# An attention and feed-forward block: keys placed ahead of the first exponential, feed-forward products reordered around the last context, two last tiles scaled and stored by ScalarE

### What is the reference?

```python
def attn(x):                                   # x: (8, 256, 128)
    q, k, v = split(x @ w_qkv.T + b_qkv, 3)    # 16 heads of 8
    scores = q @ k.T / sqrt(8) + sliding_mask(256)   # |i - j| <= 8
    return (softmax(scores) @ v) @ w_out.T + b_out

def compose(logits, A, B):                     # 32 parts of rank 64, top-k of 32 keeps all
    vals, idx = top_k(logits, 32)
    return einsum('k,kir,kro->io', softmax(vals), A[idx], B[idx])

def ffn(x):
    W1 = compose(fc1_logits, fc1_A, fc1_B)     # 128 x 512
    W2 = compose(fc2_logits, fc2_A, fc2_B)     # 512 x 128
    return gelu(x @ W1) @ W2

x = layernorm(x + attn(x))
x = layernorm(x + ffn(x))
```

### What was edited?

In ScalarE's loop over blocks the keys are placed before the first half's exponential instead of after it. At the end of the last block TensorE's fourth product of group 0, `ff_in(0, 3)`, goes ahead of the first half of the last context, and the first product of group 1, `ff_in(1, 0)`, behind the transposes of the second weight matrix; ScalarE copies that matrix before the transposed x1 of block 5. In the last group ScalarE scales tiles 0 and 1 as `zz * rstd + (-mean * rstd)` and stores them by its own DMA queue; GpSimd adds the epsilon for tiles 0 to 2.

```diff
@@ tensor: the last block
             ff_in(0, 0)
             ff_in(0, 1)
             ff_in(0, 2)
+            ff_in(0, 3)
             attend(b, 0)
             project_out(b - 1)
-            ff_in(0, 3)
-            ff_in(1, 0)
             attend(b, 1)
             turn_x1(b - 2)
             pe.wait_ge(w2t_copied, 1)
             for i in range(FI):
                 mm = pe.transpose(w2_ps[:, i * D:(i + 1) * D], w2t[:, i * P:(i + 1) * P], ident[:, :])
             mm.then_inc(w2_ready, 1)
+            ff_in(1, 0)
             ff_in(1, 1)
             project_out(b)
@@ scalar: the loop over blocks
                 if b + 2 < B:
                     place_q(b + 2)
-                if b == -1:
-                    place_k(1)
+                    place_k(b + 2)
                 exponentials(b + 1, 0)
-                if 0 <= b < B - 2:
-                    place_k(b + 2)
                 if b >= 2:
                     copy_x1T(b - 2)
@@ scalar: behind the loop
             gelu(0, 3)
-            copy_x1T(B - 3)
             act.wait_ge(w2_ready, 1)
             act.activation(w2[:, :, :].rearrange("p i d -> p (i d)"), w2_ps, ACT.Copy).then_inc(w2_copied, 1)
+            copy_x1T(B - 3)
             copy_x1T(B - 2)
@@ scalar: at its end
+            g = GROUPS - 1
+            n = g % 2
+            tiles = LAST[0]
+            a, e = tiles[0], tiles[-1] + 1
+            act.wait_ge(stored[n], 16 * (g // 2))
+            for t in tiles:
+                act.wait_ge(mv2_made, GT * g + t + 1)
+                act.activation(neg_mean[:, t:t + 1], mv2[:, n, t, 0:1], ACT.Copy, scale=-1.0).then_inc(mean_negated, 1)
+            act.wait_ge(rstd2_made, g + 1)
+            for t in tiles:
+                act.wait_ge(mean_negated, t + 1)
+                act.activation(shift2[:, t:t + 1], neg_mean[:, t:t + 1], ACT.Identity,
+                               scale=rstd2[:, n, t:t + 1]).then_inc(shift2_made, 1)
+            for t in tiles:
+                act.wait_ge(shift2_made, t + 1)
+                act.activation(yo[:, n, t, :], zz[:, n, t, :], ACT.Identity, bias=shift2[:, t:t + 1],
+                               scale=rstd2[:, n, t:t + 1]).then_inc(yo_last, 1)
+            act.wait_ge(yo_last, len(tiles))
+            act.dma_start(out_v[:, g * GT + a:g * GT + e, :], yo[:, n, a:e, :]).then_inc(stored[n], 16)
@@ sync: the last stores
-            for tiles in LAST:
+            for tiles in LAST[1:]:
                 a, e = tiles[0], tiles[-1] + 1
-                sp.wait_ge(yo_made, GT * (g - 1) + e)
+                sp.wait_ge(yo_made, GT * (g - 1) + e - len(LAST[0]))
@@ vector: the last group
-                add_eps(g, tiles[0], tiles[-1] + 1)
+                if tiles[-1] == GT - 1:
+                    add_eps(g, tiles[0], tiles[-1] + 1)
             dve.wait_ge(stored[g % 2], 16 * (g // 2))
             for k, tiles in enumerate(LAST):
-                dve.wait_ge(rstd2_made, g + k + 1)
-                for t in tiles:
-                    scale_tile(g, t)
+                if k > 0:
+                    dve.wait_ge(rstd2_made, g + k + 1)
+                    for t in tiles:
+                        scale_tile(g, t)
@@ gpsimd: the last group
-            for k, tiles in enumerate(LAST):
-                pool.wait_ge(var2_eps, g + k + 1)
+            n = g % 2
+            for k, tiles in enumerate(LAST[:-1]):
+                c = slice(tiles[0], tiles[-1] + 1)
+                pool.wait_ge(mv2_made, GT * g + tiles[-1] + 1)
+                pool.tensor_tensor(veps2[:, n, c], mv2[:, n, c, 1], epsc[:, c], ALU.add).then_inc(last_eps, 1)
+                pool.wait_ge(last_eps, k + 1)
                 power(g, tiles[0], tiles[-1] + 1)
+            pool.wait_ge(var2_eps, g + 1)
+            power(g, GT - 1, GT)
```

More of the change, by code:

```diff
@@ L131, in block_kernel @@
         rstd2 = sb("rstd2", [P, 2, GT])
+        neg_mean = sb("neg_mean", [P, GT])
+        shift2 = sb("shift2", [P, GT])
         yo = sb("yo", [P, 2, GT, D])
@@ L243, in block_kernel @@
         var2_eps = sem("var2_eps")
+        last_eps = sem("last_eps")
         rstd2_made = sem("rstd2_made")
         yo_made = sem("yo_made")
+        mean_negated = sem("mean_negated")
+        shift2_made = sem("shift2_made")
+        yo_last = sem("yo_last")
         yo_centred = sem("yo_centred")
```

### What does the profiler show before the change?

How to read it: one execution, slowest core, us unless ns; L and a number is a source line. 1 busy time by engine, 2 the same in 40 slices (tenths; PEclk the granted TensorE clock), 3 DMA queues, 4 the chain that set the end, 5 groups by cost and what they waited for, 6 DMA issues and landing times.

```text
span 113.5 us, 4053 instructions
## 1 busy us (share of the span) xinstructions
PE 106.2 (94%) x1674; PEld 77.3 (68%) x1674; DVE 85.8 (76%) x203; ACT 74.5 (66%) x138; POOL 61.9 (55%) x100
## 2 busy tenths in 40 slices
PE   5999999999999999899999999999989999999930
PEld 2677574586576478478558747768758999898920
DVE  2395999939997998996999699999547277537491
ACT  4179957839599889897989789448973180806200
POOL 8862263232499599569939939922551721301960
PEclk9999999999999999999999999999999999999997
DMA  2899989876897897970000000000000000220033
GB/s 70 263 309 355 303 258 308 247 263 196 237 318 217 270 286 211 313 255 9 0 6 0 6 0 0 6 0 6 0 6 0 0 3 28 70 79 14 0 92 92
DMA packets 10673, 14.46 MB, mean 127 GB/s; under 512 B 1056, under 2 KB 6560, under 8 KB 10656
## 3 DMA queue, kind: packets, MB, share of 16 engines
q1 hardware_dynamic: 10368, 13.88, 39.0%
q10 hardware_dynamic: 288, 0.33, 0.8%
HBM read 13.16 MB, written 1.05 MB: 125 GB/s over the span
## 4 chain that ended last, share of the span: by engine, by line
PE 43%; DMA 25%; DVE 12%; ACT 12%; issue 4%; POOL 1%; POOLq 1%; ACTq 0%
DMA parts<-in_weights 22%; PE ps L442 9%; ACT vx L571 5%; PE ps L356 5%; PE ps L381 3%; PE ps L424 3%; DVE top L695 3%; DMA xT<-in_x_t 3%; PE ps L435 3%; PE ps L436 2%; PE ps L437 2%; PE ps L403 2%; PE ps L416 2%; PE ps L393 2%; PE ps L337 2%
## 5 line engine op out<-in xcount | busy, mean ns | idle before, releaser
L424 PE MATMUL ps<-parts 128*128 128x512 f32 x44 | 23.2, 623 | 0.0
L571 ACT ACTIVATE vx<-v_sb 32x512 f32<-32x512 f32 x32 | 21.3, 665 | 1.8 <-DVE v_sb L658 1.1
L695 DVE TENSOR_REDUCE top<-ps 128x16 f32<-128x768 f32 x16 | 15.2, 947 | 6.3 <-PE ps L356 6.3
L862 POOL TENSOR_TENSOR widl<-parts,widh 128x512 fp32r<-128x512 f32 x10 | 12.9, 1286 | 8.3 <-ACT widh L586 8.3
L558 ACT ACTIVATE qx<-ps,bqm,small_sb 128x256 f32<-128x256 f32 x28 | 13.5, 564 | 4.9 <-PE ps L356 4.7
L855 POOL TENSOR_TENSOR parts<-parts,wcol 128x256 f32<-128x256 f32 x16 | 9.6, 616 | 12.4 <-DMA parts<-in_weights 11.2
L697 DVE TENSOR_TENSOR pr<-ps,top 128x768 f32<-128x768 f32 x16 | 15.3, 957 | 0.6
L381 PEld LDWEIGHTS ps<-vx,pT 128*32 128x32 f32 x768 | 9.7, 111 | 8.8 <-issue 8.5
L578 ACT ACTIVATE pr<-pr 128x768 f32<-128x768 f32 x16 | 13.4, 842 | 3.2 <-DVE pr L697 3.2
L356 PEld LDWEIGHTS ps<-kx,qx 32*128 32x128 f32 x512 | 15.4, 187 | 0.0
L703 DVE STREAM_TRANSPOSE pT<-pr 128x768 f32<-128x768 f32 x16 | 15.0, 942 | 0.2 <-ACT pr L578 0.2
(11 more groups left out here) (94 smaller groups left out, 188.1 us busy)
## 6 DMA issues: line engine op xcount, KB each, us to landing
parts<-in_weights SPq DMA_DIRECT2D x32, 320.0 KB, 4.1
xr<-in_x SPq DMA_DIRECT2D x8, 128.0 KB, 3.8
xT<-in_x_t SPq DMA_DIRECT2D x7, 128.0 KB, 4.6
out<-yo SPq DMA_DIRECT2D x3, 256.0 KB, 2.3
v_masks_sb<-in_v_masks SPq DMA_DIRECT2D x1, 200.0 KB, 3.5
late_sb<-in_late ACTq DMA_DIRECT2D x1, 192.0 KB, 3.5
xT<-in_x_t ACTq DMA_DIRECT2D x1, 128.0 KB, 3.2
wqkT<-in_w_qk_t SPq DMA_DIRECT2D x1, 128.0 KB, 3.1
```

The lines of the kernel that those rows point to most:

```text
L424: mm = pe.matmul(w_ps, parts[:, c % RING, 0:D], parts[:, c % RING, D:], start=start, stop=stop, skip_group_check=True)
L571: act.activation(vx[r, b % 2, :, :, :, u, 0:HD].rearrange("p i w j d -> p (i w) j d"), v_sb[r, :, :].rearrange("p m (j d) -> p m j d", j=N ...
L695: dve.tensor_reduce(t3, s4, AX.X, ALU.max).then_inc(max_found, 1)
L862: pool.tensor_tensor(widl[:, n, :], parts[:, c % RING, D:], widh[:, n, :], ALU.subtract).then_inc(wide_low, 1)
```

### What were the times without the change?

| | |
|---|---|
| median of 3 runs | 116.05 us (115.71 to 116.28) |
| profiled execution, its own time | 115.32 us |
| its span in the profile | 113.5 us |
| TensorE (PE) busy | 106.2 us (94%) |
| VectorE (DVE) busy | 85.8 us (76%) |
| ScalarE (ACT) busy | 74.5 us (66%) |
| GpSimd (POOL) busy | 61.9 us (55%) |
| mean granted TensorE clock | 0.993 |

### What did the forecast say?

The prediction took hand-offs between engines, not transfers, to bound the kernel where the change acts: 116.05 - 0.8 (keys) - 0.7 (products) - 0.05 (tail) = 114.5 us, range 113.7 to 115.6.

### Did it help?

The kernel now needs 2.9% less time.

| | before | changed |
|---|---|---|
| median | 115.88 us (115.71 to 116.28, 4 runs) | 112.56 us (112.09 to 113.11, 4 runs) |
| ratio, 95% interval | | 0.9711 (0.9646 to 0.9776) |
| profiled execution, its own time | 115.32 us | 112.09 us |
| span in the profile | 113.5 us | 110.3 us |

The kernel is 3.3 us faster, where 1.55 were forecast. All three parts contribute, and each more than forecast.

A forecast was written before the change was run, and what follows sets the result against it.

The forecast's parts named there:

- Keys first: ScalarE placing keys before the exponential: removes TensorE's waits before the transposes of x1, saving about 0.8 us.
- two stalls: TensorE's waits before the transposes of x1 in two blocks after block 3, 0.35 and 0.13 us, both removed.
- 0.4 of an exponential's 0.77 us: Block 3: perhaps 0.4 us of the 0.77 us exponential ahead of the keys is saved; ScalarE must still do both.
- Later exponentials as the way to end slower: Exponentials hold VectorE's transposes in about five blocks, 0.4 us each, first gain lost: 117.35 us; chance of slower 0.04.
- VectorE's stretch: From 63.46 us the chain of waits runs through VectorE; the keys' saving of 0.8 us lies all ahead of it.
- Products: End of the last block, TensorE's moved feed-forward products: about 0.9 us comes free, 0.7 counted.
- two idle gaps: TensorE idle 0.54 us before the context and 0.93 us before the second group's first product, held by the gelu.
- The discount: Products: 0.7 counted of about 0.9 us, because the last x1 tile then arrives barely in time.
- Tail: Last group: VectorE sheds two scalings and two small additions, but GpSimd's last power, 0.75 us, stays; 0.05 us counted.
- GpSimd's additions: Last group: the additions join GpSimd's queue with the last power, 0.75 us, leaving a saving of 0.05 us.

### Why was the prediction right in direction and wrong in size?

The main cause of the measured 3.3 us is that TensorE no longer waits for ScalarE from the first transposes of x1 (38 us into the span) to the first product with the second feed-forward matrix (87 us before, 84 after): first for the keys, then for the gelu. In the profiles, of the 3.20 us by which the spans differ, 1.40 lie between the scores of block 3 and those of block 7, where the keys were waited for, and 1.25 in the last block (from TensorE's transposes of x1 of block 4 to that first product), where the gelu was. Placing the keys ahead of the exponential, done alone, took the kernel from 115.41 to 113.71 us (ratio 0.9838, 0.9801 to 0.9875). Moving the products, done alone, took it to 114.26 (0.9887, 0.984 to 0.9933); the new tail alone to 114.93 (0.9953, 0.9926 to 0.9981). The product of the three ratios is 0.968, beside 0.971 measured for all (0.9646 to 0.9776): within the intervals the parts add up. The prediction named these waits and saw that they go; it had 0.8 + 0.7 + 0.05 us where the parts alone gave 1.70, 1.15 and 0.48.

- **Keys first, forecast 0.8 us: the mechanism was right, the size was half.** The prediction added two stalls that the chain calls "issue" (0.35 and 0.13 us) and 0.4 of an exponential's 0.77 us, and counted nothing behind 63.46 us, where the chain runs through VectorE. The step that failed is this sum. Where it has 0.4, 0.35, 0.13 and nothing, the scores of blocks 3 to 7 came 0.27, 0.52, 0.29 and 0.32 us closer together. The transposes behind a stall also had their weight load in the open, 0.41 us instead of 0.22. Behind 63 us the transposes waited for their keys as well (their load began at 66.72 us, after 0.93 us of idle), and the scores of blocks 6 and 7 came 8.62 us apart before and 8.30 after. And the first of these stretches is not a fixed number: with the keys behind the exponential it took 9.45, 9.99 and 10.37 us in three kernels' profiles, in which ScalarE had waited 1.21, 1.85 and 2.21 us for weights; with all keys ahead, 9.15 to 9.18 in four, with waits of up to 1.62 us. The forecast rested on the shortest of the three. With the keys ahead only in the four blocks in which x1 is transposed, the kernel took 114.07 us against 115.64, and the last three of these stretches were as short as with all keys ahead, so the gain is in those blocks.
- **Later exponentials as the way to end slower.** The prediction's rival, that they hold VectorE's transposes by 0.4 us in each of about five blocks, did not come about: VectorE's idle time in front of its transposes of the exponentials is 0.5 us in the whole changed kernel and was 0.2 before.
- **VectorE's stretch was real, but it did not hold TensorE there.** VectorE started the maxima of block 7 8.62 us after those of block 6, and 8.56 after the change. By then it was 1.16 us earlier than in the kernel before, where TensorE was 1.42 earlier. VectorE's last transposed values go to ScalarE, which places them and then takes the gelu, so with only the keys moved the last block became 0.21 us longer. Moving the products took TensorE out of that dependence: with early keys the move is worth 11.91 - 10.45 = 1.46 us in the last block, without them 1.20.

In the kernel before, the chain of waits shows that dependence (values, second weight matrix, table load, gelu, product):

```profile
79.78 0.70 ACT vx L571
...
80.50 0.60 ACT w2t L633
...
81.12 1.28 ACT L598
...
82.42 0.61 ACT hT L598
...
83.16 0.47 PE ps L435
```

- **Products, forecast 0.9 us free and 0.7 counted.** The prediction took about 0.9 us out of two idle gaps, 0.54 us before the context and 0.93 us before the second group's first product, and 0.2 off because x1's last tile would come barely in time. The step that failed was to let each move fill its own gap, and the 0.2; alone the two moves gave 1.15 us, behind the earlier keys 1.46 in the last block. The gaps are not alike. With all else changed and the first product of group 1 back in its old place the last block took 11.94 us, as if nothing had been moved (11.91): the time that the fourth product saved was waited out at the gelu. With only the fourth product put back it took 10.91. So behind the earlier keys the move of the waiting product is worth 1.0 us by itself, the move ahead of the context 0.46 more, and only after the other. The order of ScalarE's two copies changed in every kernel that moved a product and was not tried alone. With the fourth product put back the copied matrix was ready 0.69 us before it was used, so the 1.0 us does not hang on that order. In the whole change it was ready at 83.79 us and used from 84.01, and the copy now behind it takes 0.43 us, so up to about 0.2 of the 0.46 us may be the order's (an estimate from these rows). The moved product also fills the wait of the last output projection, whose weight load idled 0.41 us before. The discount was wrong as well: the last tile of x1 was ready at 88.04 us and its transposes began at 89.31.
- **Tail, forecast 0.05 us, measured 0.48 alone.** The step that failed was to let GpSimd's additions eat what VectorE saves. From the start of VectorE's sum for tile 1 to VectorE's last addition it is 2.66 us instead of 2.80, from there to the end of the last power 0.79 instead of 0.98, and the span ends 2.1 to 2.2 us after the last scaling where it was 2.3 to 2.4. SyncE now issues two stores in 0.91 us instead of three in 1.38; the store by ScalarE's queue is issued at 107.64, before the last scaling.

Left open: why the last power takes less (0.75 us before, about 0.60 after). VectorE runs four scalings in that stretch before the change and two after; whether the two engines hinder each other there was not tried. It was not tried either how much of the store's 0.2 us is the shorter queue.

### What carries over to other kernels?

A stall in the chain was only part of what a wait cost here (0.35 of 0.52 us): add the weight load that is not hidden behind it, look for the same wait where the chain runs through another engine, and ask how the wait grows when the stage ahead (here the weights) comes late in another execution. Where an engine does two things in a row, put first the one that another engine waits for at once, even if the other is longer. A gap that is filled ahead of a later wait for the same slow chain is only moved to that wait: take the instruction that waits out of the way first, and fill gaps after that.

### What did the runs show of the hardware?

In these traces a weight load whose matmul waits for a semaphore stayed behind that wait. In the kernel before, the keys were placed at 47.70 and 57.18 us; the load of the transposes that wait for them began at 47.77 and 57.25, after 1.15 and 0.93 us of idle, and its matmul 0.03 us later. Where the keys had been placed early, at 55.60 us in the changed kernel, the load began at 55.75, 0.43 us ahead of its matmul at 56.18, while other matmuls ran. The Trainium skill, "TensorE: Matmul & The Clock Gate", section "Step-by-step: what each phase is for", says that TensorE pulls weight loads ahead of matmuls in flight where the row groups do not conflict or the load goes to the background weight buffer; the load at 55.75 agrees, and the loads at 47.77 and 57.25 show where it ended here.

The change of ScalarE's table between the last copy and the first gelu cost its load and no more. In the changed kernel with the first product of group 1 put back, the load took 1.28 us from 79.53, 0.02 us behind the end of the copy, and the gelu began at 80.82. The Trainium skill, "ScalarE: Activation LUTs", section "What ACT_TABLE_LOAD costs", gives the same 1283 ns for the load, but adds a drain for about 2.66 us in all; this trace does not show the drain. ScalarE's scaling at the end, an identity after the gelus, needed no further load: the changed kernel has two table loads, as before.
